# The add of x and the store of the result moved into the 1024-token stage, with y laid tokens by channels

## The chip, the cores and the metric

The kernel runs on one core of a Trainium2 chip. The metric is device time in microseconds of one execution. "Rows n" names a group of lines of the trace; ACTq and SPq are the sequencers' own rows, on which an issue of a transfer shows.

## What is computed

Input and output are 1 x 128 x 224 x 224, float32. The result is x + F(groupnorm(x)), where F is two transformer blocks one after the other, over windows of 7 x 7 pixels ("b") and over windows of 32 x 32 pixels ("g", seven by seven of them). Both have 4 heads of 32 channels:

```
def tblock(x, ...):
    net = mha(x, qkv_w, proj_w, proj_b, rel_table, rel_idx) + x
    net = layernorm(net, ln_g, ln_b)
    shortcut = net
    net = net @ fc1_w.T + fc1_b
    net = net @ fc2_w.T + fc2_b
    return net + shortcut

def unbind_win(x, wh, ww, H, W):
    C = x.shape[-1]
    x = x.reshape(-1, H // wh, W // ww, wh, ww, C).transpose(0, 5, 1, 3, 4, 2)
    return x.reshape(-1, H, W, C)

...
net = unbind_win(net.reshape(nb, h, w, ch), gh, gw, H, W).transpose(0, 3, 1, 2)
...
x = x + _L0_conv_ref(_gn(x), ...)
```

unbind_win reshapes without turning the axes back, so the second block's result goes into the image in a mixed order. Of one row of seven windows take the 7 x 1024 tokens with the window as the fast index, token m of window w at 7 m + w. Number q of them, q = 128 f + p, belongs to output channel p and to place f of a run of 56 pixels; the block's own channel c and the row of windows say which run, number 7 c + row.

## The kernel before

Four stages follow one another: setup (constants, weights, the statistics of x), the block stage (7 x 7 windows, its result in DRAM as net1), the 1024-token stage (`grid_stage`), and the last stage. In the 1024-token stage channels lie on the partitions and the 1024 tokens of a window along the free axis. It is written out as 51 bodies, w = -1 to 49 (`over`), of 32 steps. A step s handles one unit, 128 queries of one head: PE makes its scores, DVE adds the bias and takes the minimum (L1228), ACT takes the exponential one step later (L1162), PE transposes the probabilities three steps later (L1059), ACT copies the first half out of PSUM (L1153) and DVE the second (L1217), and PE multiplies them with the values (L1102). PE may write a half of `g_t_ps` again only once its copy is done (`pt_copied`).

The other products of a window share one PSUM bank, `g_m_ps`, and stand in a table written by hand, `GRID_TURNS` with `TURN_STEPS`: k, q and v of window w + 1, "mn" (the mean of w), "pj" (projection), "var" (variance) and "y" (fc1 and fc2 folded into one matrix `mlp_t`, applied to z). ACT reads k and q (L1121), v, the mean (L1132) and the variance (L1136, L1141: rstd by Ln and Exp); DVE reads pj (L1197, it makes z) and y (L1205). y of the window before has its two pieces at steps 0 and 2 for the first half of the tokens and at 18 and 20 for the second, and is read a step after.

rstd comes as 128 x 128 with four distinct rows. `spread_rstd` on SP's queue writes these to DRAM and loads them back spread over all partitions (L972, L977); DVE multiplies y by it (L1205), POOL adds the bias `out_b` by partition (L1279, `finish`), and SP stores `fin` to net2, a half window at a time (L937). SP's queue also carries, in the order of its body: the inverses of the row sums out and in (L945, L951), the tokens of window w + 2 (L459), the stacks of k and of q for the next window (L445, 16 transfers each), and the mean out and in (L959, L964). POOL splits k and q into high and low halves (L1269, L1271), squares z (L1286) and takes the mean off (L1302).

`last_stage` runs over 7 tiles. For each, SP loads 3584 KB of net2 (L1355), POOL loads as much of x (L1365), ACT mixes the seven windows' tokens (L1378), PE transposes 128 x 128 blocks (L1399), DVE adds the result to x (L1412), and ACT's queue stores (L1381). Rows and image have two buffers each.

Of the kernel before, what the change touches and what calls it, by code (L numbers as in the profile page):

```python
# [32 lines left out]
P = 128  # L33
# [41 lines left out]

STAT_COLS = 512
# [3 lines left out]
NCHUNK = HW * HW // CHUNK  # L80

# [56 lines left out]
def build(nc, x, w, out, net1, net2, inverses, token_rows):  # L138
# [4 lines left out]
    with ExitStack() as ctx:  # L143
        def sb(name, shape, dt=F32, on=ctx):
# [12 lines left out]
        out_b = {p: sb(f"out_b_{p}", [P, 1]) for p in "bg"}  # L157
        gbias = sb("gbias", [P, NH, GSPAN, GW])
# [3 lines left out]
                    qkv_t=qkv_t, proj_t=proj_t, mlp_t=mlp_t, proj_b=proj_b, out_b=out_b,  # L162
                    gbias=gbias, bbias=bbias)
        tokens = sb("tokens", [P, GT])
        tokens_in = ctx.enter_context(nc.semaphore("g_tokens_in"))
        with ExitStack() as early:
            first = block_buffers(nc, early)
            with ExitStack() as own:
                setup_stage(nc, own, x_flat, w, kept, first)
            with ExitStack() as own:  # L170
                block_stage(nc, own, x_flat, net1, net_flat, kept, first, tokens, tokens_in)
        with ExitStack() as own:
            grid_stage(nc, own, net1, net2, inverses, token_rows, kept, tokens, tokens_in)
        with ExitStack() as own:
            last_stage(nc, own, x_flat, net2, out_flat, kept)
# [14 lines left out]
def setup_stage(nc, own, x_flat, w, c, first):  # L190
# [21 lines left out]
    gm_t = {p: sb(f"gm_t_{p}", [P, P]) for p in "bg"}  # L212
    ps = own.enter_context(nc.psum_tensor("ps_setup", [P, 8, 512], F32))
# [14 lines left out]
    with nc.Block() as block:  # L228
# [95 lines left out]
        def _(t):  # L324
# [31 lines left out]

            t.wait_ge(bbias_loaded, 16)
# [14 lines left out]
        def _(v):  # L372
# [31 lines left out]
            for n, p in enumerate("bg"):  # L404
# [6 lines left out]
                link(v.tensor_scalar(c["proj_t"][p][:, :], c["proj_t"][p][:, :], proj_sum[p][:, 0:1], None, ALU.add))  # L411
            assert at == D_STATS - 1
# [4 lines left out]
            v.wait_ge(pe, 5)  # L417
# [3 lines left out]
            v.wait_ge(pe, 6)  # L421
# [13 lines left out]
D_STATS = 1 + 2 * 3 + 2 * 6 + 1  # L435
# [386 lines left out]
def grid_stage(nc, own, net1, net2, inverses, token_rows, c, tokens, tokens_in):  # L822
# [27 lines left out]
    rstd = sb("g_rstd", [P, HALF])  # L850
    y = sb("g_y", [P, HALF])
    fin = sb("fin", [P, 2, HALF])
# [24 lines left out]
    rstd_out, rstd_in = sem("g_rstd_out"), sem("g_rstd_in")  # L877
# [41 lines left out]
    INV_BLOCKS = P // SQUARE  # L919

# [4 lines left out]
    with nc.Block() as block:  # L925
        @block.sync
        def _(sp):
# [38 lines left out]
            def spread_rstd(v, half):  # L966

                n = count(v, half)
                sp.wait_ge(rstd_made, n)
                if positive(n - 1):  # L970
                    sp.wait_ge(rstd_in, 16 * (n - 1))
                sp.dma_start(token_rows[1, 0:HALF].rearrange("(a t) -> a t", a=TILE_COLS),  # L972
                             rstd_s[0:P:SQUARE, :]).then_inc(rstd_out, 16)
                sp.wait_ge(rstd_out, 16 * n)
                if positive(n - 1):
                    sp.wait_ge(taken["y"], n - 1)
                sp.dma_start(rstd[:, :], bass.AP(token_rows.tensor, GT, [[0, P], [1, HALF]])).then_inc(rstd_in, 16)  # L977

            def body(w, wh, p):
                if there(w - 1, NWIN):  # L980
                    spread_rstd(w - 1, 0)
                    inverse(w - 1, 1)
# [11 lines left out]
                if there(w - 1, NWIN):  # L994
                    spread_rstd(w - 1, 1)
                if there(w, NWIN):
                    inverse(w, 0)
# [12 lines left out]
        def _(t):  # L1010
            def product(w, p, turn_at, kind, half, v, piece, pieces):
# [27 lines left out]
                elif kind == "var":  # L1039
                    t.wait_ge(sq_made, count(v, half))  # L1040
                    n = HALF // TILE_COLS
                    for a in range(TILE_COLS):
                        mm = t.matmul(m_ps[SQUARE * a:SQUARE * (a + 1), 0:n], c["mean_w"][:, 0:SQUARE],
                                      sq[:, a * n:(a + 1) * n], start=True, stop=True)
                else:
                    mm = t.matmul(m_ps[:, to], mlp_t[:, :], z[:, to], start=True, stop=True)
# [67 lines left out]
        def _(a):  # L1114
            def read_bank(kind, half, v, p):
# [17 lines left out]
                elif kind == "var":  # L1133
# [5 lines left out]
                    if positive(n - 1):  # L1139
                        a.wait_ge(rstd_out, 16 * (n - 1))  # L1140
                    a.activation(rstd_s[:, :], lnv[:, :], ACT.Exp, scale=-0.5).then_inc(rstd_made, 1)  # L1141

            def body(w, wh, p):
                for s in range(UNITS):
# [11 lines left out]
                    if there(v, NWIN):  # L1156
                        n = v * UNITS + u
                        a.wait_ge(biased, n + 1)
                        if u == 0 and positive(v - 1):
# [3 lines left out]
                                     accum_out=row_sum[:, v % 2, u:u + 1]).then_inc(exp_done, 1)  # L1163
                    for _, kind, half, at in turns_at(w, s):
# [6 lines left out]
            over(a, body)  # L1171

        @block.vector
        def _(v_):
# [8 lines left out]
            def read_bank(kind, half, v, p):  # L1183
# [16 lines left out]
                elif kind == "y":  # L1200
                    v_.wait_ge(made["y"], n)
                    v_.wait_ge(rstd_in, 16 * n)
                    if positive(n - 1):
                        v_.wait_ge(fin_done, n - 1)
                    v_.tensor_tensor(y[:, :], m_ps[:, :], rstd[:, :], ALU.mult).then_inc(taken["y"], 1)  # L1205

            def body(w, wh, p):
                for s in range(UNITS):
# [25 lines left out]
                    for half in range(2):  # L1234

                        if s == WIN_STEPS[half] and there(w + 2, NWIN):
                            turn_tokens(w + 2, half)
                        if s == O_DONE[half] and there(w - half, NWIN):
# [20 lines left out]
        def _(g):  # L1259
# [28 lines left out]
            def body(w, wh, p):  # L1288
                if there(w - 1, NWIN):
                    finish(w - 1, 0)  # L1290
                if there(w + 1, NWIN):
                    split("k", 0, w + 1)
                    split("k", 1, w + 1)
                if there(w - 1, NWIN):
# [10 lines left out]
                if there(w + 1, NWIN):  # L1305
                    split("q", 1, w + 1)
                if there(w, NWIN):
# [6 lines left out]
def last_stage(nc, own, x_flat, net2, out_flat, c):  # L1314

    def sb(name, shape, dt=F32):
        return own.enter_context(nc.sbuf_tensor(name, shape, dt))  # L1320
# [4 lines left out]
    ROW = GN_ * GT  # L1325
    PIX = ROW // P
    TILES = GN_
    PIECES = GT // P
    rows = [sb(f"rows{p}", [P, GN_, GT]) for p in range(2)]
    mixed = sb("mixed", [P, 2, P, GN_])  # L1330
    img = [sb(f"img{p}", [P, P, PIX]) for p in range(2)]
    t_ps = own.enter_context(nc.psum_tensor("l_t_ps", [P, 4, 2, 512], F32))

    rows_in = [sem(f"l_rows_in{p}") for p in range(2)]
    img_in = [sem(f"l_img_in{p}") for p in range(2)]
    stored = [sem(f"l_stored{p}") for p in range(2)]
    mix_done = sem("l_mixed")
    turned = sem("l_turned")
    added = sem("l_added")
    net2_rows = bass.AP(net2.tensor, 0, [[ROW, P * GN_], [1, ROW]])  # L1340

    def over(eng, body):

        body(0, 0, 0)
        with eng.Fori(0, (TILES - 1) // 2) as i:  # L1345
            body(i * 2 + 1, i, 1)
            body(i * 2 + 2, i + 1, 0)

    with nc.Block() as block:
        @block.sync  # L1350
        def _(sp):
            def load(t, th, p):
                if positive(t - 1):
                    sp.wait_ge(mix_done, (t - 1) * PIECES)
                sp.dma_start(rows[p][:, :, :].rearrange("p w m -> p (w m)"),  # L1355
                             net2_rows[bass.ds(t * P, P), :]).then_inc(rows_in[p], 16)

            over(sp, load)

        @block.gpsimd  # L1360
        def _(g):
            def load(t, th, p):
                if positive(t - 1):
                    g.wait_ge(stored[p], 16 * th)
                g.dma_start(img[p][:, :, :].rearrange("p r t -> p (r t)"),  # L1365
                            x_flat[:, bass.ds(t * P * PIX, P * PIX)]).then_inc(img_in[p], 16)

            over(g, load)

        @block.scalar  # L1370
        def _(a):
            def body(t, th, p):
                a.wait_ge(rows_in[p], 16 * (th + 1))
                for k in range(PIECES):
                    n = t * PIECES + k
                    if positive(n - 1):
                        a.wait_ge(turned, n - 1)
                    a.activation(mixed[:, k % 2, :, :].rearrange("p m w -> p w m"),  # L1378
                                 rows[p][:, :, k * P:(k + 1) * P], ACT.Copy).then_inc(mix_done, 1)
                a.wait_ge(added, (t + 1) * PIECES)  # L1380
                a.dma_start(out_flat[:, bass.ds(t * P * PIX, P * PIX)],  # L1381
                            img[p][:, :, :].rearrange("p r t -> p (r t)")).then_inc(stored[p], 16)

            over(a, body)
            a.wait_ge(stored[0], 16 * ((TILES + 1) // 2))
            a.wait_ge(stored[1], 16 * (TILES // 2))

        @block.tensor
        def _(t_):
            def body(t, th, p):  # L1390
                for k in range(PIECES):
                    n = t * PIECES + k
                    t_.wait_ge(mix_done, n + 1)
                    if positive(n - 3):
                        t_.wait_ge(added, n - 3)
                    flat = mixed[:, k % 2, :, :].rearrange("p m w -> p (m w)")
                    for j in range(GN_):
# [59 lines left out]
```

## Time and profile before

| | us |
|---|---|
| median of 3 runs (4789.13 to 4795.7) | 4789.35 |
| the profiled execution's own time | 4791.61 |
| its span | 4790.0 |

The mean granted clock of TensorE over the span is 0.974 of full speed. In the page, each digit is the busy share of a fortieth of the span in tenths; the chain of waits is followed back from the last instruction; a line of the timeline has start, duration, engine, line, operation, output and inputs, and in brackets the idle time before it and what ended it. Of the span 4790.0 us, PE is busy for 4524.8, DVE for 4069.0, ACT for 3785.8 and POOL for 1301.6.

### The profile page before, as it was taken

Reading aid. Unit: us, or ns where it says so; the run is one execution under the profiler, and the core shown is the slowest. Engines: PE = TensorE matmul, PEld = TensorE weight load, DVE = VectorE, ACT = ScalarE, POOL = GpSimd, SP = SyncE. Lnnn points to the kernel's source line nnn. Section 1 sums busy time; section 2 is a strip of 40 time slices with the busy share of each in tenths; the row PEclk is TensorE's granted clock in tenths of the full one; section 3 lists DMA queues with packets and bytes.
Section 4 is the critical chain, followed back from the end, with each engine's and each line's share of the span. In section 5 each row is a group of like instructions: output and inputs, shape, how many; then the busy total and the mean of one; then the engine's idle time right before and its main releaser. Section 6 shows DMA issues by size and latency. Waiting matters only on the chain. (4 is left out here: it accounts for less than half of the span.)

```text
span 4790.0 us, 121306 instructions
## 1 busy us (share of the span) xinstructions
PE 4524.8 (94%) x46986; PEld 3158.4 (66%) x46986; DVE 4069.0 (85%) x6656; ACT 3785.8 (79%) x6727; POOL 1301.6 (27%) x967
## 2 busy tenths in 40 slices
PE   3999999997999999999999999999999999999943
PEld 2677777764666666666666666666666666666623
DVE  6888888885899889889988998998899889899923
ACT  1777777775888888888888888888888888888844
POOL 1555555552212212212221221222122122222100
PEclk7999999998999999999999999999999999999967
DMA  8666666652222222222222222222222222222178
GB/s 273 150 162 163 163 162 160 162 143 67 69 66 72 70 65 69 72 70 68 70 72 65 69 73 71 68 70 70 65 70 71 69 72 69 68 65 72 53 291 364
DMA packets 489568, 500.91 MB, mean 105 GB/s; under 512 B 271299, under 2 KB 390187, under 8 KB 486187
## 3 DMA queue, kind: packets, MB, share of 16 engines
q1 hardware_dynamic: 483176, 437.40, 34.3%
q10 hardware_dynamic: 4499, 30.09, 1.6%
q0 software_dynamic: 1328, 25.70, 1.3%
q8 instruction: 377, 6.18, 0.6%
q14 instruction: 188, 1.54, 0.1%
HBM read 209.14 MB, written 78.27 MB: 60 GB/s over the span
## 5 line engine op out<-in xcount | busy, mean ns | idle before, releaser
L1228 DVE CUSTOM_DVE_ANT_0 g_probs<-g_s_ps,gbias 128x1024 f32<-128x1024 f32 x1568 | 1904.0, 1214 | 21.5 <-PE g_s_ps L1079 18.6
L1162 ACT ACTIVATE g_probs<-g_probs,row_min 128x1024 f32<-128x1024 f32 x1568 | 1796.6, 1146 | 6.2 <-DVE row_min L1228 5.3
L1059 PEld LDWEIGHTS g_t_ps<-ident,g_probs 128*128 128x128 f32 x12544 | 1402.1, 141 | 419.5 <-issue 289.2
L1059 PE MATMUL g_t_ps<-ident,g_probs 128*128 128x128 f32 x12544 | 1672.6, 276 | 0.4 <-ACT g_probs L1162 0.2
L1217 DVE COPY g_probs_t<-g_t_ps 128x512 f32<-128x512 f32 x1568 | 1077.1, 687 | 336.0 <-PE g_t_ps L1059 333.3
L1153 ACT ACTIVATE g_probs_t<-g_t_ps 128x512 f32<-128x512 f32 x1568 | 933.5, 595 | 460.6 <-PE g_t_ps L1059 457.8
L1079 PE MATMUL g_s_ps<-g_kstack,g_qstack 128*128 128x512 f16 x3136 | 934.3, 380 | 7.9 <-DMA g_qstack<-g_ql 7.3
L1102 PE MATMUL g_o_ps<-g_probs_t,g_vals 128*32 128x256 f32 x12544 | 838.8, 385 | 0.4 <-DVE g_probs_t L1217 0.4
L1102 PEld LDWEIGHTS g_o_ps<-g_probs_t,g_vals 128*32 128x32 f32 x12544 | 327.9, 109 | 466.0 <-issue 268.5
L1279 POOL TENSOR_SCALAR fin<-g_y,out_b_g 128x512 f32<-128x512 f32 x98 | 153.5, 1566 | 802.6 <-issue 778.1
L1079 PEld LDWEIGHTS g_s_ps<-g_kstack,g_qstack 128*128 128x128 f16 x3136 | 306.9, 98 | 27.4 <-DMA g_qstack<-g_ql 7.6
L1286 POOL TENSOR_TENSOR g_sq<-g_z 128x512 f32<-128x512 f32 x98 | 102.1, 1042 | 762.1 <-DVE g_z L1197 762.1
L816 POOL TENSOR_SCALAR done_strip<-y,out_b_b 128x392 f32<-128x392 f32 x128 | 209.2, 1634 | 354.0 <-DVE y L779 269.1
L1162 ACT ACTIVATION_READ_ACCUMULATOR g_probs<-g_probs,row_min 128x1 f32 x1568 | 300.8, 192 | 0.0
L1024 PE MATMUL g_m_ps<-win,qkv_t_g 128*128 128x256 f32 x784 | 241.8, 391 | 15.4 <-DVE win L1181 12.1
L675 ACT ACTIVATE vals<-m_ps 64x512 f32<-64x512 f32 x128 | 75.7, 592 | 193.7 <-PE m_ps L596 193.7
L799 POOL TENSOR_TENSOR shifted<-score,row_max 128x784 f32<-128x784 f32 x128 | 195.0, 1523 | 95.5 <-DVE row_max L746 95.5
L1269 POOL CAST g_kh<-g_kq 128x512 f16<-128x512 f32 x98 | 59.9, 611 | 561.6 <-ACT g_kq L1121 561.6
L1024 PEld LDWEIGHTS g_m_ps<-win,qkv_t_g 128*128 128x128 f32 x784 | 144.2, 192 | 93.4 <-DVE g_y L1205 24.8
L1399 PE MATMUL l_t_ps<-ident,mixed 128*128 128x128 f32 x392 | 71.7, 344 | 126.4 <-ACT mixed L1378 73.7
L1269 POOL CAST g_qh<-g_kq 128x512 f16<-128x512 f32 x98 | 59.9, 611 | 452.5 <-ACT g_kq L1121 452.5
L807 POOL TENSOR_SCALAR res<-xn,proj_b_b 128x1568 f32<-128x1568 f32 x32 | 158.0, 4939 | 77.3 <-DVE xn L724 77.3
(155 smaller groups left out, 5569.9 us busy)
## 6 DMA issues: line engine op xcount, KB each, us to landing
stack<-parts SPq DMA_DIRECT2D x1024, 98.0 KB
chunk<-in_x SPq DMA_DIRECT2D x49, 512.0 KB, 8.1
strip<-in_x SPq DMA_DIRECT2D x32, 784.0 KB, 7.9
net<-done_strip SPq DMA_DIRECT2D x32, 784.0 KB, 4.4
tokens<-net SPq DMA_DIRECT2D x196, 128.0 KB, 2.8
g_kstack<-g_kh SPq DMA_DIRECT2D x392, 64.0 KB, 2.0
g_kstack<-g_kl SPq DMA_DIRECT2D x392, 64.0 KB, 2.0
g_res<-token_rows SPq DMA_DIRECT2D x49, 512.0 KB, 3.6
```

The costliest lines, as they stand in the source:

```text
L799: g.tensor_tensor(shifted[:, :, :], score[:, b, :, :], spread(row_max[:, b, :], 2, BT), ALU.subtract).then_inc(shift_done, 1)
L807: g.tensor_scalar(res[:, 1 - p, :], xn[:, 1 - p, 0:STRIP], c["proj_b"]["b"][:, 0:1], None, ALU.add).then_inc(res_made, 1)
L816: g.tensor_scalar(dst, y[:, b, :].rearrange("p (w r c) -> p w r c", r=BW, c=BW), c["out_b"]["b"][:, 0:1], None, ALU.add).then_inc(unit_don ...
L1024: mm = t.matmul(m_ps[:, to], qkv_t[:, at:at + P], win[1 - p][:, cols], start=True, stop=True)
L1059: mm = t.transpose(t_ps[:, k, m * P:(m + 1) * P], probs[:, u % BUFS, at:at + P], c["ident"][:, :])
L1079: mm = t.matmul(s_ps[:, b, k * 512:(k + 1) * 512], qstack[p][:, h, qt * P:(qt + 1) * P], kstack[p][:, h, k * 512:(k + 1) * 512], start=Tru ...
L1102: mm = t.matmul(o_ps[HD * h:HD * (h + 1), col:col + QG * P], vals[pv][:, kt, HD * h:HD * (h + 1)], probs_t[g % 2][:, h, kt, :], start=(kt ...
L1153: a.activation(probs_t[g % 2][:, h, 0:4, qi * P:(qi + 1) * P], t_ps[:, 0, :], ACT.Copy).then_inc(pt_copied[0], 1)
L1162: a.activation(of, of, ACT.Exp, bias=row_min[:, u % BUFS:u % BUFS + 1], scale=-1.0, accum_out=row_sum[:, v % 2, u:u + 1]).then_inc(exp_don ...
L1217: v_.tensor_copy(probs_t[g % 2][:, h, 4:8, qi * P:(qi + 1) * P], t_ps[:, 1, :].rearrange("p (k q) -> p k q", k=4)).then_inc(pt_copied[1], 1)
L1228: v_.tensor_tensor_reduce(probs[:, s % BUFS, :], s_ps[:, b, :], c["gbias"][:, h, at:at + GW, :].rearrange("p r c -> p (r c)"), 1.0, 3.0e38 ...
L1279: g.tensor_scalar(fin[:, half, :], y[:, :], c["out_b"]["g"][:, 0:1], None, ALU.add).then_inc(fin_done, 1)
```

## The change

- y is computed with tokens on the partitions: z is the stationary operand, four pieces of 128 columns for each half (`product`). The variance's product takes its columns in another order, so that a transpose of `rstd_s` on DVE (`turn_rstd`, at steps 2 and 20) gives rstd by partition. `spread_rstd` and its two transfers for each half are gone. DVE multiplies y straight into `fin`, and POOL adds `out_row`, the bias laid along the free axis, in place. `out_row` is made once in the setup by one more product and two more operations of DVE.
- net2 holds tokens by channels, in the mixed order, in rows of 512 bytes.
- In windows 1 to 4 of each row of windows but the first, ACT's queue carries two slabs of 16 channels of the row of windows before: at step 5 (and 19) it issues four loads from net2, 1792 pieces of 64 bytes each, and one load of x, 2048 pieces of 224 bytes; POOL adds them (`add_slab`); at step 15 (and 29) it issues the store. That makes 48 slabs, 6 of the 7 rows of windows.
- `last_stage` has the seventh row only: x for it is loaded in body 49 into the space of `gbias` (four transfers of 32 channels), the rows come in four transfers from the queues of SP and ACT, DVE adds, and four stores go out. PE and POOL have nothing to do there.

The diff, its core:

```diff
+def pixels(flat, row, c0, n):
+    return bass.AP(flat.tensor, (c0 * GN_ + row) * PIX, [[HW * HW, P], [GN_ * PIX, n], [1, PIX]])
+
+def mixed_rows(net2, row, f0, nf, c0, n):
+    return bass.AP(net2.tensor, (row * ROW_TOKENS + f0 * P) * P + c0, [[P, P], [P * P, nf], [1, n]])
...
+            link(v.tensor_scalar(diag[:, :], ident[:, :], c["out_b"]["g"][:, 0:1], float(P), ALU.mult, ALU.mult))
...
+            link(v.tensor_copy(c["out_row"][:, :], ps[:, 5, P:2 * P]))
...
+    RSTD_STEP = [2, 20]
+    LAST_X_STEP = 8
+    SLAB_LOAD, SLAB_STORE = [5, 19], [15, 29]
...
-                dst = net2[:, bass.ds(w * GT + half * HALF, HALF)]
-                sp.dma_start(dst, fin[:, half, :]).then_inc(stored[half], 16)
+                row, col = w // GN_, w % GN_
+                dst = bass.AP(net2.tensor, (row * ROW_TOKENS + half * HALF * GN_ + col) * P,
+                              [[GN_ * P, P], [P * GN_ * P, QT // 2], [1, P]])
+                sp.dma_start(dst, fin[:, half, :, :]).then_inc(stored[half], 16)
...
-            def spread_rstd(v, half):
...
-                sp.dma_start(rstd[:, :], bass.AP(token_rows.tensor, GT, [[0, P], [1, HALF]])).then_inc(rstd_in, 16)
...
-                    mm = t.matmul(m_ps[:, to], mlp_t[:, :], z[:, to], start=True, stop=True)
+                    for m in range(to.start, to.stop, P):
+                        mm = t.matmul(m_ps[:, m:m + P], z[:, m:m + P], mlp_t[:, :], start=True, stop=True)
...
+            def load_slab(n):
+
+                row, c0 = n // SLABS, n % SLABS * SLAB_C
+                if n % SLABS == 0:
+                    for half in range(2):
+                        a.wait_ge(stored[half], 16 * GN_ * (row + 1))
+                if positive(n):
+                    a.wait_ge(slab_stored, 16 * n)
+                for f0 in range(0, PIX, SLAB_F):
+                    a.dma_start(slab[:, f0:f0 + SLAB_F, :],
+                                 mixed_rows(net2, row, f0, SLAB_F, c0, SLAB_C)).then_inc(slab_in, 16)
+                a.dma_start(slab_x[:, :, :], pixels(x_flat, row, c0, SLAB_C)).then_inc(slab_in, 16)
+
+            def store_slab(n):
+                a.wait_ge(slab_added, n + 1)
+                a.dma_start(pixels(out_flat, n // SLABS, n % SLABS * SLAB_C, SLAB_C),
+                             slab_x[:, :, :]).then_inc(slab_stored, 16)
...
+                    for k in range(2):
+                        if slab_of(w, k) is not None and s == SLAB_LOAD[k]:
+                            load_slab(slab_of(w, k))
+                        if slab_of(w, k) is not None and s == SLAB_STORE[k]:
+                            store_slab(slab_of(w, k))
...
-                    v_.tensor_tensor(y[:, :], m_ps[:, :], rstd[:, :], ALU.mult).then_inc(taken["y"], 1)
+                    v_.tensor_tensor(fin[:, half, :, :], m_ps[:, :].rearrange("p (m c) -> p m c", c=P),
+                                     spread(rstd_t[:, ::SQUARE], 2, P), ALU.mult).then_inc(taken["y"], 1)
...
+            def add_slab(n):
+                g.wait_ge(slab_in, 16 * SLAB_LOADS * (n + 1))
+                g.tensor_tensor(slab_x[:, :, :], slab_x[:, :, :], slab[:, :, :].rearrange("p f c -> p c f"),
+                                ALU.add).then_inc(slab_added, 1)
```

ACT's instructions in body 8 of the 1024-token stage, steps 3 to 7, before: each pair is a step's copy out of `g_t_ps` and its exponential; then the read of k and of the mean.

```order
L1153 ACTIVATE g_probs_t<-g_t_ps 128x4x128
L1162 ACTIVATE g_probs,g_row_sum<-g_probs,row_min 128x1024
L1153 ACTIVATE g_probs_t<-g_t_ps 128x4x128
L1162 ACTIVATE g_probs,g_row_sum<-g_probs,row_min 128x1024
L1153 ACTIVATE g_probs_t<-g_t_ps 128x4x128
L1162 ACTIVATE g_probs,g_row_sum<-g_probs,row_min 128x1024
L1121 ACTIVATE g_kq<-g_m_ps 128x512
L1153 ACTIVATE g_probs_t<-g_t_ps 128x4x128
L1162 ACTIVATE g_probs,g_row_sum<-g_probs,row_min 128x1024
L1132 ACTIVATE g_mean_s<-g_m_ps 128x256
```

The same steps with the change:

```order
L1206 ACTIVATE g_probs_t<-g_t_ps 128x4x128
L1215 ACTIVATE g_probs,g_row_sum<-g_probs,row_min 128x1024
L1159 DMA g_slab<-net 128x14x16 x4
L1161 DMA g_slab_x<-in_x 128x16x56
L1206 ACTIVATE g_probs_t<-g_t_ps 128x4x128
L1215 ACTIVATE g_probs,g_row_sum<-g_probs,row_min 128x1024
L1174 ACTIVATE g_kq<-g_m_ps 128x512
L1206 ACTIVATE g_probs_t<-g_t_ps 128x4x128
L1215 ACTIVATE g_probs,g_row_sum<-g_probs,row_min 128x1024
L1185 ACTIVATE g_mean_s<-g_m_ps 128x256
```

The five issues of a slab stand between step 5's exponential and step 6's copy; nothing else in ACT's order moved.

DVE in the same stage at steps 20 and 21, before (a step is a copy out of `g_t_ps` and the bias with its minimum, which shows as two rows of ISA):

```order
L1217 COPY g_probs_t<-g_t_ps 128x4x128
L1228 ISA g_probs,row_min<-g_s_ps,gbias 128x1024
L1228 ISA row_min 128x1
L1217 COPY g_probs_t<-g_t_ps 128x4x128
L1228 ISA g_probs,row_min<-g_s_ps,gbias 128x1024
L1228 ISA row_min 128x1
L1205 TENSOR_TENSOR g_y<-g_m_ps,g_rstd 128x512
L1217 COPY g_probs_t<-g_t_ps 128x4x128
```

The same steps with the change:

```order
L1292 COPY g_probs_t<-g_t_ps 128x4x128
L1303 ISA g_probs,row_min<-g_s_ps,gbias 128x1024
L1303 ISA row_min 128x1
L1280 STREAM_TRANSPOSE g_rstd_t<-g_rstd_s 128x128
L1292 COPY g_probs_t<-g_t_ps 128x4x128
L1303 ISA g_probs,row_min<-g_s_ps,gbias 128x1024
L1303 ISA row_min 128x1
L1271 TENSOR_TENSOR fin<-g_m_ps,g_rstd_t 128x512
L1292 COPY g_probs_t<-g_t_ps 128x4x128
```

One instruction more, the transpose of rstd, stands a step ahead of the read of y, and y is read into `fin`.

## Rows read from the trace of the kernel before

**Rows 1.** The page: busy tenths in 40 equal slices of the span.

```profile
PE   3999999997999999999999999999999999999943
DMA  8666666652222222222222222222222222222178
```

**Rows 2.** By stretches: us, PE, PEld, DVE, ACT, POOL busy (instructions), clock, DMA share, GB/s.

```profile
1203.80:4495.20 3291.40, 3290.26 (x30269) 2275.18 (x30268) 2961.77 (x5075) 2809.94 (x5030) 691.83 (x611) 1.00 0.27 69
2464.50:2534.50 70.00, 69.98 (x646) 48.39 (x645) 63.01 (x109) 59.76 (x108) 14.71 (x13) 1.00 0.27 70
4588.10:4790.00 201.90, 71.67 (x392) 57.35 (x392) 58.99 (x56) 95.87 (x56) 3.81 (x7) 0.69 0.92 382
```

**Rows 3.** The chain that ended last, in order of time: start us, us, what.

```profile
4699.88 24.44 DMA img<-in_x
```

**Rows 4.** DMA issues: out<-in, queue, count, KB each, median us from issue to landing.

```profile
net<-fin SPq DMA_DIRECT2D x98, 256.0 KB, 2.4
rows<-net SPq DMA_DIRECT2D x7, 3584.0 KB, 22.5
g_qstack<-g_ql SPq DMA_DIRECT2D x386, 64.0 KB, 2.0
```

**Rows 5.** The same view of two stretches, of small and of large pieces.

```profile
2547.25:2549.75 2.50, 2.50 (x31) 1.64 (x33) 2.50 (x5) 2.50 (x5) 1.19 (x2) 1.00 1.14 179
4590.00:4640.00 50.00, 19.45 (x112) 15.23 (x112) 16.93 (x16) 27.28 (x16) 0.00 (x0) 0.70 0.99 421
```

**Rows 6.** Single lines of DVE and POOL: count, duration ns min/median/max, first and last start.

```profile
L1412 DVE TENSOR_TENSOR img<-l_t_ps,img x56: 1076/1091/1096, 4610.2 to 4778.4; 128x896 f32<-128x896 f32 x56
...
L1181 DVE STREAM_TRANSPOSE win<-tokens x98: 670/706/712, 1113.2 to 4423.7; 128x512 f32<-128x512 f32 x98
...
L1251 DVE STREAM_TRANSPOSE g_inv_t<-g_row_inv x98: 211/211/214, 1174.9 to 4565.5; 128x32 f32<-128x32 f32 x98
...
L1302 POOL TENSOR_TENSOR g_res<-win,g_res x49: 2366/2377/2392, 1176.1 to 4527.8; 128x1024 f32<-128x1024 f32 x49
```

**Rows 7.** The tail of the 1024-token stage, timeline: start us, us, engine, line, operation.

```profile
4578.19 2.08 PE L1046 MATMUL g_m_ps<-g_z,mlp_t_g 128*128 128x256 f32 x4 [0.48 <-ACT g_lnv L1136]
4583.20 0.69 DVE L1205 TENSOR_TENSOR g_y<-g_m_ps,g_rstd 128x512 f32<-128x512 f32 x1 [7.42 <-DMA g_rstd<-token_rows]
```

**Rows 8.** Groups by line on PE: busy, mean ns | idle.

```profile
L1024 PE MATMUL g_m_ps<-win,qkv_t_g 128*128 128x256 f32 x784 | 241.8, 391 | 15.4 <-DVE win L1181 12.1 <-ACT g_kq L1121 2.2
L1028 PE MATMUL g_m_ps<-qkv_t_g,win 128*128 128x128 f32 x784 | 105.4, 278 | 1.5 <-ACT g_kq L1121 0.7 <-ACT g_vals L1127 0.7
```

**Rows 9.** SP's queue and PE at a window's end and start, timeline.

```profile
2528.69 0.59 SPq L445 DMA_DIRECT2D g_qstack<-g_ql  x1
...
2533.56 0.59 PE L1079 MATMUL g_s_ps<-g_kstack,g_qstack 128*128 128x512 f16 x2
...
2545.95 2.48 SPq L459 DMA_DIRECT2D tokens<-net  x4
```

**Rows 10.** ACT and its queue while the stages begin, timeline.

```profile
5.91 12.69 ACTq L258 DMA_DIRECT2D qkv_t_g<-in_g_qkv_t  x1
...
1127.89 0.60 ACT L1127 ACTIVATE g_vals<-g_m_ps 128x512 f32<-128x512 f32 x1 [2.16 <-PE g_m_ps L1028]
1127.90 0.61 ACTq L445 DMA_DIRECT2D g_qstack<-g_qh  x1
...
1135.93 0.60 ACT L1127 ACTIVATE g_vals<-g_m_ps 128x512 f32<-128x512 f32 x1 [7.44 <-issue]
```

**Rows 11.** ACT and PE within one window, timeline.

```profile
2504.71 1.15 ACT L1162 ACTIVATE g_probs<-g_probs,row_min 128x1024 f32<-128x1024 f32 x1
...
2505.91 1.09 PE L1059 MATMUL g_t_ps<-ident,g_probs 128*128 128x128 f32 x8
2506.60 0.60 ACT L1153 ACTIVATE g_probs_t<-g_t_ps 128x512 f32<-128x512 f32 x1 [0.65 <-PE g_t_ps L1059]
...
2507.70 1.04 PE L1059 MATMUL g_t_ps<-ident,g_probs 128*128 128x128 f32 x8
```

More of the change, by code:

```diff
@@ L434 @@
 BIAS_BANKS = (0, 1, 6, 7)
-D_STATS = 1 + 2 * 3 + 2 * 6 + 1
+D_DIAG = 1 + 2 * 3 + 2 * 6 + 1
+D_STATS = D_DIAG + 2
 D_GROUPVAR = D_STATS + 4
@@ L819, in _, with grid_stage @@
             over(g, body)
-def grid_stage(nc, own, net1, net2, inverses, token_rows, c, tokens, tokens_in):
+def grid_stage(nc, own, x_flat, net1, net2, out_flat, inverses, token_rows, c, tokens, tokens_in, last_x_in):
     def sb(name, shape, dt=F32):
@@ L849, in grid_stage @@
     rstd_s = sb("g_rstd_s", [P, HALF // TILE_COLS])
-    rstd = sb("g_rstd", [P, HALF])
-    y = sb("g_y", [P, HALF])
-    fin = sb("fin", [P, 2, HALF])
+    rstd_t = sb("g_rstd_t", [P, HALF // TILE_COLS])
+    fin = sb("fin", [P, 2, QT // 2, P])
+    slab = sb("g_slab", [P, PIX, SLAB_C])
+    slab_x = sb("g_slab_x", [P, SLAB_C, PIX])
     s_ps = own.enter_context(nc.psum_tensor("g_s_ps", [P, 2, GT], F32))
@@ L1237, in body @@
                             turn_tokens(w + 2, half)
+                        if s == RSTD_STEP[half] and there(w - 1, NWIN):
+                            turn_rstd(w - 1, half)
                         if s == O_DONE[half] and there(w - half, NWIN):
@@ L1311, in _, with last_stage @@
             over(g, body)
-def last_stage(nc, own, x_flat, net2, out_flat, c):
-    def sb(name, shape, dt=F32):
-        return own.enter_context(nc.sbuf_tensor(name, shape, dt))
+def last_stage(nc, own, net2, out_flat, img, img_in):
     def sem(name):
         return own.enter_context(nc.semaphore(name))
[L1325 to L1338, printed above, removed]
-    added = sem("l_added")
[L1340 to L1347, printed above, removed]
+    rows = own.enter_context(nc.sbuf_tensor("rows", [P, PIX, P], F32))
+    LOADS = PIX // SLAB_F
+    GROUPS = P // LAST_C
+    rows_in = [sem(f"l_rows_in{k}") for k in range(LOADS)]
+    added = sem("l_added")
+    stored = [sem(f"l_stored{k}") for k in range(2)]
@@ L1349, in last_stage, with store @@
     with nc.Block() as block:
+        def store(eng, k, done):
+            eng.wait_ge(added, LOADS - 1 + k + 1)
+            eng.dma_start(pixels(out_flat, GN_ - 1, k * LAST_C, LAST_C),
+                          img[:, k * LAST_C:(k + 1) * LAST_C, :]).then_inc(done, 16)
         @block.sync
         def _(sp):
[L1352 to L1368, printed above, removed]
+            for k in range(0, LOADS, 2):
+                f0 = k * SLAB_F
+                sp.dma_start(rows[:, f0:f0 + SLAB_F, :],
+                             mixed_rows(net2, GN_ - 1, f0, SLAB_F, 0, P)).then_inc(rows_in[k], 16)
@@ L1370, in _ @@
+            for k in range(0, GROUPS, 2):
+                store(sp, k, stored[0])
+            sp.wait_ge(stored[0], 16 * GROUPS // 2)
         @block.scalar
         def _(a):
[L1372 to L1397, printed above, removed]
-                        at = (j % 4) * P
-                        mm = t_.transpose(t_ps[:, k % 4, j // 4, at:at + P], flat[:, j * P:(j + 1) * P], c["ident"][:, :])
-                    mm.then_inc(turned, 1)
-            over(t_, body)
+            for k in range(1, LOADS, 2):
+                f0 = k * SLAB_F
+                a.dma_start(rows[:, f0:f0 + SLAB_F, :],
+                            mixed_rows(net2, GN_ - 1, f0, SLAB_F, 0, P)).then_inc(rows_in[k], 16)
@@ L1404, in _ @@
+            for k in range(1, GROUPS, 2):
+                store(a, k, stored[1])
+            a.wait_ge(stored[1], 16 * GROUPS // 2)
         @block.vector
         def _(v):
[L1406 to L1412 removed]
@@ L1414, in _, with add @@
-            over(v, body)
+            def add(k, c0, n):
+                part = img[:, c0:c0 + n, k * SLAB_F:(k + 1) * SLAB_F]
+                new = rows[:, k * SLAB_F:(k + 1) * SLAB_F, c0:c0 + n].rearrange("p f c -> p c f")
+                v.tensor_tensor(part, part, new, ALU.add).then_inc(added, 1)
+            v.wait_ge(img_in, 16 * GROUPS)
+            for k in range(LOADS):
+                v.wait_ge(rows_in[k], 16)
+                if k + 1 < LOADS:
+                    add(k, 0, P)
+                else:
+                    for g in range(GROUPS):
+                        add(k, g * LAST_C, LAST_C)
```

94 lines of the change are left out of this document (57 added, 37 removed).

## The prediction

> **What bounds the kernel now.** I read the page first: the digits of PE stand at 9 from the tenth slice to the thirty-eighth and fall to 4 and 3 in the last two, where the DMA digits rise from 2 to 7 and 8 [rows 1]. So there are two bounds, and I took the busy time by stretches to separate them [rows 2]. From 1203.8 to 4495.2 us lie 47 windows of the 1024-token stage, 70.0 us each, with PE busy for 3290.3 of 3291.4 us at the full clock: it waits for nobody. In one window DVE is busy for 63.0 us, ACT for 59.8 and POOL for 14.7 of 70.0, and the DMA share is 0.27. After 4588.1 us the last stage takes 201.9 us at a DMA share of 0.92 and 382 GB/s. The chain of waits shows the same: near its end it goes through a load of x of 24.4 us [rows 3]. Seven tiles of 3584 KB are loaded as rows, as many as x, and as many stored [rows 4].
>
> The change takes six sevenths of those bytes into a stage whose DMA engines are mostly free, and pays for it on ACT, whose instructions PE waits for. The sum is a fixed gain minus a cost that recurs 48 times.
>
> **The last stage.** Removed: 201.9 us. Put in its place: one row of windows. A packet's price comes from two stretches: in 2547.25 to 2549.75 us, where 128-byte pieces of net1 are loaded, the engines move 179 GB/s, so 128 x 16 / 179 = 11.4 ns per packet and engine; in 4590 to 4640 us, with pieces of 28672 bytes, 421 GB/s, so 1090 ns [rows 5]. The line through both is 6.6 ns plus 0.038 ns per byte: an estimate of 9 ns for 64 bytes, 15 for 224, 26 for 512. The row's loads are 56 x 128 packets of 512 bytes, 448 per engine: 11.7 us, and 2.4 us to land, as for net<-fin [rows 4]. DVE adds 896 elements in 1.09 us [rows 6], so the third load's 1792 take 2.2 and the first 32 channels of the fourth 0.6: 16.9 us to the first store. The stores are 16384 packets of 224 bytes, 1024 per engine: 15.5 us, and 2.4 to land. Sum 34.8 us, gain 201.9 - 34.8 = **167 us**. Bounds: with 11.4 ns for a stored packet 31, with 26 ns 46 us. The strided row of the add is covered by either.
>
> The Trainium skill (DMA: Bandwidth & Descriptors, Specifications) asks for at least 512 bytes for line rate and says that below it the engine does a read-modify-write. The rows show a price that grows with bytes; if each 224-byte store cost two such passes, the sum would be 15 us higher.
>
> **The tail of the 1024-token stage.** Before, the last rstd goes out to DRAM and back: y starts at 4583.20, having waited for g_rstd [rows 7]. Now DVE turns it in 0.3 us and y waits for its product, which ends at 4580.27: 2.9 us saved. But x for the last row is loaded in the same tail, in 4 transfers of 4096 packets, beside the round trip of the inverses; this may delay it by as much. I take 0, bounds -3 and +4.
>
> **The small edits.** y's product is 4 pieces of 128 columns instead of 2 of 256; PE's rows for v, which already has that form, and for 256 columns show 278 ns and 391 ns each [rows 8], and PE's total of both is the same columns: 0. DVE gets a transpose of 128 x 128 per half: between 0.21 us for 32 columns and 0.71 for 512 [rows 6], 0.3 us, 98 times. DVE has 7 us free in a window; all shown it is 30 us, hidden it is 0. I take 3, since PE's queue holds work. The multiply has the same size and takes the same 0.69 us [rows 7]. On POOL a slab's add of 896 elements costs 2.1 us by the 2.38 for 1024 [rows 6], twice, in a window where POOL has 55 us free. It stands behind a split and ahead of the square that var needs, so if a slab is late the square is late, then var, rstd and y. SP loses two round trips per window. The setup's extra row product is about 1 us on DVE and PE. Together **+4**.
>
> **The slabs: traffic.** Each is 7168 packets of 64 bytes, and 2048 of 224 bytes in and out: per engine (448 x 9 + 256 x 15) / 1000 = 7.9 us, twice in 70 us, on top of a share of 0.27. There is room. The load is issued at step 5 or 19 and POOL wants it after the split at step 10 or 24, five steps of 2.19 us = 11 us later; the transfers need 6 us and 2 to land. The store follows at 15 or 29, and the next load waits for it 4 or 8 steps later. The tightest neighbour is qstack: its last issue starts at 2528.69, takes 0.59 and lands after 2.0 us, at 2531.3, and the first scores that read it start at 2533.56 [rows 4, 9]; the second slab's store puts 1.9 us of packets beside it. It fits, with little left.
>
> **The slabs: ACT.** This decides. ACT's sequencer issues 4 + 1 transfers in one go behind an exponential. It overlaps with the exponential that runs: at 1127.89 an activation and at 1127.90 an issue start together, and the next activation starts at 1135.93, behind the twelfth issue, having been idle for 7.44 us [rows 10]. How long may such a burst (B) be? An exponential starts at 2504.71; the next copy starts 1.89 us later, at 2506.60, ends at 2507.20, and PE's transposes, which need its bank, start at 2507.70: 1.89 + 0.50 = 2.4 us [rows 11]. Beyond 2.4 us PE waits, and as PE has no idle time each us is lost. At the first burst ACT has also a read of k and the mean to do in the next two steps; I add 0.3 us, 24 times, 7 us.
>
> No row has an issue of 1792 or 2048 packets. Nearest is the issue of tokens, 1024 packets each: 4 in 2.48 us, 0.6 each, where issues of 32 rows cost 0.59 as well [rows 9]. So the low end is a flat price: 0.4 + 4 x 0.6 = 2.8 us. The high end is a price per packet: 9216 x 2.48 / 4096 = 5.6 us. I take the middle, 4.2, because one row is compatible with both: 48 x (4.2 - 2.4) + 7 = **93 us**, ends 26 and 161. A store alone (0.4 to 1.2 us) is under 2.4 and free.
>
> **Sum:** 4791.6 - 167 + 0 + 4 + 93 = 4722 us against the profiled execution, which stands 2.3 us above the median of the runs: **4720 us**.
>
> **Rivals.**
> *A, flat issue.* B = 2.8 to 3.4 us. For it: 0.59 us for few packets and 0.6 for 1024. Against: 1792 is outside what is shown. 4791.6 - 167 + 4 + 26 = 4655. The Trainium skill (DMA: Bandwidth & Descriptors, Anatomy of one DMA) states this rule: many descriptors can be emitted before their cost shows. By that rule alone the time would be this one.
> *B, price per packet.* 5.6 us: 4791.6 - 167 + 4 + 161 = 4790, no difference.
> *C, slower: the queue holds ACT.* At 5.91 us an issue of 128 rows holds ACT's queue for 12.69 us, with the DMA engines full [rows 10]. If the queue takes no more until most of a slab's packets are gone, B is the first issue and the transfer itself, 0.4 + (448 x 9 + 128 x 15) / 1000 = 6.4 us, and the time 4791.6 - 167 + 4 + 48 x 4.0 + 7 = 4828; single holds as long as that row's would cost far more. It decides from B = 5.9 on. Against it: tokens' 256 packets per engine went out at 0.6 us per issue with the engines over 1.1 busy [rows 5, 9], and 576 per engine is only twice that.
> *D, contention.* The slab's packets delay qstack or the inverses beyond their 2 us of margin: 1 to 2 us in each of 24 windows on top, about 4755.
> *E, the change does less than it says.* The last stage's short stores cost twice: 4735.
>
> **How the numbers follow.** Chances: forecast 0.40, A 0.32, B 0.09, C 0.11, D 0.05, E 0.03. The measurement can tell about 0.2%, 10 us, from no change. Faster is forecast, A, D and E, 0.80; the same is B, 0.09; slower is C, 0.11. The range runs from 4640, A with a burst of 2.5 us, to 4810, B and the near side of C; outside lie C's far side and a flat price with a shorter last stage.
>
> **What would show it.** The ACT queue's issues of g_slab: 5 of them in 4 us (A: under 3; C: over 5.9, with single ones of several us). The period of windows with slabs 3.5 to 4 us above the 70.0 of those without; PE's transposes waiting for ACT's copy just behind steps 5 and 19 and nowhere else. The last stage at 35 us from the first row load, with stores at half of it. The tail unchanged within 4 us. I am wrong if the windows without slabs change too (then it is DVE's transpose or y), if POOL waits at the slab's add past step 15, or if the last stage's stores run far under 200 GB/s.

## The result, and the profile after

| | before | with the change |
|---|---|---|
| median, us | 4792.52 (4 runs, 4789.13 to 4795.71) | 4938.39 (4 runs, 4934.33 to 4945.58) |
| ratio [95% interval] | 1 | 1.0306 [1.0288, 1.0324] |
| profiled execution, own time (span) | 4791.61 (4790.0) | 4945.58 (4943.5) |

The change is slower by 3.1%. Its four executions lie within 11 us, and a variant below that was executed once is read only where it differs by more. The page of the changed kernel, its busy tenths and clock by slices:

```profile
PE   3999999988999998998999989998999989999895
DVE  6888888877988877897779877897789877887785
ACT  1777777766888777887778777887778777877783
PEclk7999999998999999999999999999999999999997
DMA  7666666642222344324442455225442454234435
```

Against [rows 1] the two slices of the last stage with an idle PE are gone, and PE, DVE and ACT now show dips from slices 14 to 16 on, in groups, where the DMA digits rise from 2 to 4 and 5: the windows with slabs. The mean, read once per window (first and last start in the row), gives the length of the stage; the rows of the kernel before and of the change:

```profile
L1132 ACT ACTIVATE g_mean_s<-g_m_ps x49: 378/384/384, 1152.6 to 4510.5; 128x256 f32<-128x256 f32 x49
```

```profile
L1185 ACT ACTIVATE g_mean_s<-g_m_ps x49: 382/384/387, 1155.6 to 4823.0; 128x256 f32<-128x256 f32 x49
```

48 windows took 3357.9 us and take 3667.4: 309.5 more. The last stage fell from 201.9 us [rows 2] to 39.5 (4903.99 to 4943.5, rows below), 162.4 less. Of the rest, 3.0 us stand ahead of the first mean, which is no more than chance (in the variants below it starts anywhere from 1150.9 to 1163.8 us), and 3.4 between the last mean and the last stage (77.6 us before, 81.0 now). 309.5 - 162.4 + 3.0 + 3.4 = 153.5 us, the difference of the spans.

So the saving came as forecast and the stage gave back nearly twice as much. One burst, with what waits for it, is the second slab of the first window that has slabs (ACT and its queue, timeline):

```profile
1747.66 1.15 ACT L1215 ACTIVATE g_probs<-g_probs,row_min 128x1024 f32<-128x1024 f32 x1
1747.67 1.40 ACTq L1159 DMA_DIRECT2D g_slab<-net  x2
1748.72 0.19 ACT L1215 ACTIVATION_READ_ACCUMULATOR g_probs<-g_probs,row_min 128x1 f32 x1
1749.10 2.70 ACTq L1159 DMA_DIRECT2D g_slab<-net  x2
1751.83 1.35 ACTq L1161 DMA_DIRECT2D g_slab_x<-in_x  x1
1753.23 0.60 ACT L1206 ACTIVATE g_probs_t<-g_t_ps 128x512 f32<-128x512 f32 x1 [4.33 <-issue]
```

And the first slab of that window (ACT, its queue, SP's queue and PE):

```profile
1709.66 1.32 ACTq L1159 DMA_DIRECT2D g_slab<-net  x2
...
1710.88 4.60 SPq L502 DMA_DIRECT2D tokens<-net  x4
1711.01 3.62 ACTq L1159 DMA_DIRECT2D g_slab<-net  x2
...
1714.65 3.07 ACTq L1161 DMA_DIRECT2D g_slab_x<-in_x  x1
...
1717.77 0.60 ACT L1206 ACTIVATE g_probs_t<-g_t_ps 128x512 f32<-128x512 f32 x1 [6.93 <-issue]
...
1718.51 1.94 PE L1094 MATMUL g_t_ps<-ident,g_probs 128*128 128x128 f32 x8 [5.74 <-ACT g_probs_t L1206]
```

Two things are to be seen. The five issues hold ACT's sequencer for 5.5 us here and 8.1 us there, while the exponential they overlap lasts 1.15. And once PE has stood for 5.7 us, its eight transposes take 1.94 us, where they take 1.04 or 1.09 in [rows 11]. The chain of waits has the sum for the first (view of the waits):

```profile
PE g_t_ps L1094 <- ACT g_probs_t L1206: 197.6, 48, 6.7
```

48 waits, one for each slab, 4.1 us in the mean, none elsewhere. The second is the clock, in the stretch of four windows with slabs and one after them (us, then busy us of PE, PEld, DVE, ACT and POOL, clock, DMA share, GB/s):

```profile
1705.00:2022.00 317.00, 283.11 (x2504) 193.53 (x2497) 245.65 (x423) 228.85 (x411) 75.89 (x60) 0.95 0.51 88
```

There the granted clock is 0.95 in the mean, that is 1.00 with pieces at half (1.2 GHz instead of 2.4), where the same stage has 1.00 in [rows 2]. Over the whole stage, from the first mean to the last, it is 0.97:

```profile
1155.60:4823.00 3667.40, 3459.35 (x31254) 2385.32 (x31252) 3049.51 (x5275) 2864.85 (x5135) 795.41 (x669) 0.97 0.38 74
```

Over the 24 windows the bursts last 7.4 us in the mean at step 5 and 5.6 at step 19; the single issues 0.4, 0.9, 1.6, 1.7 and 1.8 us.

### The profile page after: what moved, and what is told of

Its sections match the earlier page's. It is cut to its first block and busy times, and to the rows that moved or that the text cites. A ratio compares the mean times of both kernels' runs of the same rounds, so it can differ in the third digit from the quotient of the medians.

```text
span 4943.5 us, 120952 instructions
## 1 busy us (share of the span) xinstructions
PE 4558.9 (92%) x46988; PEld 3170.0 (64%) x46988; DVE 4056.5 (82%) x6707; ACT 3685.6 (75%) x6671; POOL 1388.3 (28%) x1008
## 3 DMA queue, kind: packets, MB, share of 16 engines
q10 hardware_dynamic: 577059, 77.81, 11.3%
## 5 line engine op out<-in xcount | busy, mean ns | idle before, releaser
L1094 PE MATMUL g_t_ps<-ident,g_probs 128*128 128x128 f32 x12544 | 1715.7, 281 | 198.2 <-ACT g_probs_t L1206 197.6
L1094 PEld LDWEIGHTS g_t_ps<-ident,g_probs 128*128 128x128 f32 x12544 | 1427.8, 143 | 615.1 <-issue 514.7
L1114 PE MATMUL g_s_ps<-g_kstack,g_qstack 128*128 128x512 f16 x3136 | 954.5, 387 | 7.8 <-DMA g_qstack<-g_ql 7.2
L1137 PE MATMUL g_o_ps<-g_probs_t,g_vals 128*32 128x256 f32 x12544 | 863.8, 394 | 0.4 <-DVE g_probs_t L1292 0.4
L1353 POOL TENSOR_TENSOR fin<-fin,out_row 128x512 f32<-128x512 f32 x98 | 125.5, 1280 | 888.1 <-DVE fin L1271 888.1
L798 DVE TENSOR_TENSOR probs<-expd,row_inv 128x784 f32<-128x784 f32 x128 | 172.6, 1348 | 4.7 <-PE m_ps L669 0.4
```

Of the source, the lines that this page charges most:

```text
L798: v.tensor_tensor(probs[:, 1 - b, :, :, 0:BT].rearrange("p n h m -> p h n m"), expd[:, 1 - b, :, :].rearrange("p (h n) m -> p h n m", h=NH ...
L1094: mm = t.transpose(t_ps[:, k, m * P:(m + 1) * P], probs[:, u % BUFS, at:at + P], c["ident"][:, :])
L1114: mm = t.matmul(s_ps[:, b, k * 512:(k + 1) * 512], qstack[p][:, h, qt * P:(qt + 1) * P], kstack[p][:, h, k * 512:(k + 1) * 512], start=Tru ...
L1137: mm = t.matmul(o_ps[HD * h:HD * (h + 1), col:col + QG * P], vals[pv][:, kt, HD * h:HD * (h + 1)], probs_t[g % 2][:, h, kt, :], start=(kt ...
```

## The experiments

All edits are made on the changed kernel, 9 and 10 on top of 2. "Stage" is the first to the last mean, as above; the run without slabs is what the others are measured against.

**1. No slabs.**

```diff
-SLAB_WINS = (1, 2, 3, 4)
-NSLAB = (GN_ - 1) * SLABS
+SLAB_WINS = ()
+NSLAB = 0
```

> Leaves out the slabs: six sevenths of the output stay unwritten; the last row's stage and the new form of y stay. Theory 1 (all of the loss comes from the slabs in their 24 windows, 12 us each): every window takes 70.3 us and the time is about 4943 - 295 = 4650 us. Theory 2 (the new form of y, DVE's transpose or the last stage carry a good part of it): it stays above 4700 us.

Measured: 4651.05 us, ratio 0.9702 [0.9686, 0.9718]. The stage:

```profile
L1185 ACT ACTIVATE g_mean_s<-g_m_ps x49: 379/383/384, 1155.8 to 4529.8; 128x256 f32<-128x256 f32 x49
```

3374.0 us: 293.4 of the change's 309.5 are the slabs', and 16.1 come from the rest of it, in every window alike (70.3 us against 70.0).

**2. The same transfers, one issue a step.** j is the number of the load; j = 4 is x.

```diff
-                        if slab_of(w, k) is not None and s == SLAB_LOAD[k]:
-                            load_slab(slab_of(w, k))
+                        if slab_of(w, k) is not None and 0 <= s - SLAB_LOAD[k] < SLAB_LOADS:
+                            load_slab(slab_of(w, k), s - SLAB_LOAD[k])
```

> The five loads of a slab are issued one a step, at steps 5 to 9 and 19 to 23, all else as in the change. Theory 1 (the issues hold ACT because they come back to back): each issue takes 0.4 to 1 us, PE never waits for ACT's copy, windows with slabs take 70.3 to 71 us and the time is 4650 to 4670 us. Rival (the packets themselves disturb the stage, by contention with stacks, tokens and inverses): windows with slabs stay above 75 us and the time above 4770 us.

Measured: 4653.21 us, ratio 0.9705 [0.9688, 0.9721]: as without slabs, though all packets move. ACT's queue in the first window with slabs, and the same stretch by busy time:

```profile
1713.86 0.39 ACTq L1160 DMA_DIRECT2D g_slab<-net  x1
...
1715.72 0.37 ACTq L1160 DMA_DIRECT2D g_slab<-net  x1
...
1722.64 0.38 ACTq L1163 DMA_DIRECT2D g_slab_x<-in_x  x1
```

```profile
1705.00:2022.00 317.00, 315.64 (x2934) 218.96 (x2930) 285.01 (x496) 268.59 (x481) 83.35 (x68) 1.00 0.52 96
```

An issue of 1792 or 2048 packets costs 0.37 to 0.40 us in the mean if it stands alone (x's at step 9, behind four others, 0.51), less than I had even for the flat price. The stage takes 3374.0 us, to the tenth as without slabs. PE is busy for 315.6 of 317 us at the full clock beside a DMA share of 0.52. The rival of contention falls.

**3. Nine shorter issues back to back,** of 7 x 128 packets and x's 2048.

```diff
-                for f0 in range(0, PIX, SLAB_F):
+                for f0 in range(0, PIX, 7):
```

> The same packets of a slab in eight loads of 7 x 128 pieces and one of x, back to back as in the change. If an issue has a flat price the burst grows by 4 x 0.4 to 0.6 us, to 7.5 us at step 19 (5.6 before) and the time by some 90 us. If the queue takes packets at the pace at which the engines drain them, the burst stays within 0.5 us of 5.6 (step 19) and 7.4 us (step 5), and the time within 20 us of the change.

Measured: 4983.01 us (one run). The bursts grow by 0.6 us at step 5 (to 8.0) and 0.45 at step 19 (to 6.05), PE's waits to 223.1 us in all, the stage by 40 and the time by 45. Four more issues at a flat price would have been 1.6 us or more. The queue theory holds in the main, with a remainder for each issue; the growth at step 5 lies just outside what it allowed (0.5 us), and its bound of 20 us on the time was too narrow.

**4 to 6. Fewer of the loads,** then x's, back to back; what is left out of a slab is zero.

```diff
-                for f0 in range(0, PIX, SLAB_F):
+                for f0 in range(0, 1 * SLAB_F, SLAB_F):
```

> Only the first of the four loads of a slab is issued, then x's (the other three quarters of each slab are zeros, so the result is wrong there): 240 packets per engine instead of 576. Queue theory: the second issue takes under 1 us, the burst is 1.3 to 1.6 us, below the 2.4 us that PE bears; windows with slabs take 70.3 to 70.7 us and PE's clock stays at 1.00 there; about 4655 us. If x's issue has a price of its own (1.8 us in the change wherever it stands), the burst is 2.2 us.

> Two of the four loads of a slab, then x's, back to back (the other half of each slab is zeros): 352 packets per engine. By the change's own issues the burst is 0.4 + 0.9 + 1.6 = 2.9 to 3.2 us; PE waits for what is over 2.4 us, 0.5 to 0.8 us, 48 times, and with so short a stop the clock stays at 1.00: 25 to 40 us over the 4651 without slabs. If each stop has a fixed price in clock, over 80 us.

> Three of the four loads, then x's (a quarter of each slab is zeros): 464 packets per engine. Burst 4.3 us at step 19 and 5 to 6 at step 5, PE waits 2 and 3 us: 48 x 2.5 = 120 us over 4651; and if the clock falls after stops of 2 to 3 us as it did after those of 5 us, 40 to 50 us more.

| run | packets per engine | burst, step 5 / 19, us | PE's waits for ACT's copy, us | PE's busy time in the stage over that without slabs, us | mean clock in the stage | stage over that without slabs, us | time, us |
|---|---|---|---|---|---|---|---|
| one load | 240 | 1.3 / 1.5 | none | 0.05 | 1.00 | 0.2 | 4651.2 |
| two loads | 352 | 3.1 / 3.2 | 36.9 | 8.2 | 1.00 | 46.8 | 4696.56 |
| three loads | 464 | 5.0 / 4.5 | 115.0 | 54.9 | 0.99 | 170.2 | 4829.92 |
| the change | 576 | 7.4 / 5.6 | 197.6 | 95.9 | 0.97 | 293.4 | 4938.39 |
| nine issues | 576 | 8.0 / 6.05 | 223.1 | 110.3 | 0.96 | 333.7 | 4983.01 |

The waits of two loads, three loads and nine issues are these rows:

```profile
PE g_t_ps L1094 <- ACT g_probs_t L1206: 36.9, 41, 2.3
```

```profile
PE g_t_ps L1094 <- ACT g_probs_t L1206: 115.0, 48, 3.3
```

```profile
PE g_t_ps L1094 <- ACT g_probs_t L1206: 223.1, 48, 6.8
```

Waits follow 48 x (B - 2.4), with B the mean of the two: 35, 113, 196 and 222 us. What stands beside them is PE's own work, which takes longer: by 8 us with waits up to 2.3 us, 55 with waits up to 3.3, 96 with waits up to 6.7. With two loads that isn't the clock:

```profile
1153.70:4574.50 3420.80, 3371.74 (x31254) 2338.40 (x31253) 3044.84 (x5275) 2860.77 (x5136) 795.80 (x669) 1.00 0.36 76
```

The clock is full there, and where the 8 us come from no run tells. From three loads on most of it is the clock. With one load x's issue takes 1.0 us in the mean, so it has no price of its own of 1.8. Two loads came 5 us above what was expected of them, three loads 9 us.

**7. The first burst at step 8.**

```diff
-    SLAB_LOAD, SLAB_STORE = [5, 19], [15, 29]
+    SLAB_LOAD, SLAB_STORE = [8, 19], [15, 29]
```

> As the change, with the first burst at step 8 instead of 5. There SP's queue no longer loads tokens beside it (its issue of four took 4.6 us beside the burst, 2.5 alone). Theory (both queues are held by the same engines' backlog): the first burst falls from 7.4 to 5.6 us, as the second, PE waits 1.8 us less and keeps more of its clock, and the time falls by 24 x 2 to 24 x 3 us, to some 4870 to 4895. If the length of the first burst has to do with what ACT does next, nothing changes.

Measured: 4858.9 us (one run), 80 less than the change. The burst falls from 7.4 to 5.1 us, below the one at step 19, and PE's waits to 135.5 us.

```profile
PE g_t_ps L1094 <- ACT g_probs_t L1206: 135.5, 48, 5.1
```

On SP's queue the four issues of tokens last 2.5 us again, where beside the 24 bursts of the change they last 4.0 in the mean. So each queue is held longer when both have packets for the same engines. The gain is larger than expected because the burst fell below 5.6 us and PE bears more at step 8: of the stage's 86.7 us, 62.1 are waits, where 24 x 1.8 = 43 were expected, and 24.6 are PE's faster work. At step 8 PE waits 2.3 us behind a burst of 5.1, so it bears 2.75; at steps 5 and 19 of the change it is 2.36. That the tokens are what lengthened the burst is argued from the rows of both queues; no run moved the tokens and left the burst at step 5.

**8. The same bytes in half the packets.**

```diff
-                    a.dma_start(slab[:, f0:f0 + SLAB_F, :],
-                                 mixed_rows(net2, row, f0, SLAB_F, c0, SLAB_C)).then_inc(slab_in, 16)
+                    a.dma_start(slab[:, f0:f0 + SLAB_F, :].rearrange("p (a b) c -> p a (b c)", b=2),
+                                 mixed_rows(net2, row, f0, SLAB_F // 2, c0 // 32 * 32, 2 * SLAB_C)).then_inc(slab_in, 16)
```

> As the change, back to back, but each load takes 7 x 128 pieces of 128 bytes where it took 14 x 128 of 64: the same bytes and half the packets (it takes 32 channels of half the tokens, so the result is wrong there). If packets hold the queue: the loads cost 0.6 to 0.7 us each behind the first, as those of 7 x 128 pieces in the run with nine issues, the burst is 3.6 to 4 us at step 19, PE waits 1.2 to 2.5 us and the time is 4740 to 4790 us. If bytes hold it: 5.6 us and about 4940.

Measured: 4720.53 us (one run), some 20 us below the expected span. Bursts 3.6 and 3.7 us, PE's waits 61.5 us (48 x 1.25 = 60), and the clock 0.987 over the span as in the spread run. Packets hold the queue, not bytes: there are 352 per engine, as with two loads, whose burst is 3.1 us. The stage is 69.8 us over that without slabs: the waits and, at a clock of 1.00, 8.3 us of PE's work, as with two loads.

```profile
PE g_t_ps L1094 <- ACT g_probs_t L1206: 61.5, 48, 3.1
```

**9. Spread, and DVE's transpose a step earlier.**

```diff
-    RSTD_STEP = [2, 20]
+    RSTD_STEP = [1, 19]
```

> The spread issues, and DVE's transpose of rstd one step earlier (1 and 19 instead of 2 and 20). In the spread kernel a window takes 70.3 us where the kernel before has 70.0. Theory: at step 2 DVE has the reciprocal, its transpose and rstd's transpose, y is read 0.3 us later and PE's next product waits for the bank; moved, the windows take 70.0 us and the time falls by 48 x 0.3 = 15 us, to about 4638. Rival: the 0.3 us are PE's own, from the four short pieces of y; then the windows stay at 70.3 and the time at 4653.

Measured: 4636.56 us, ratio 0.9673 [0.966, 0.9686], the best of all and faster than both kernels. The stage:

```profile
L1187 ACT ACTIVATE g_mean_s<-g_m_ps x49: 379/384/384, 1158.6 to 4518.5; 128x256 f32<-128x256 f32 x49
```

3359.9 us, 14.1 less than without slabs and 2.0 more than before. So the 0.3 us a window, in the windows without slabs too, were the place of a 0.31 us transpose, not y's short pieces and not DVE's load.

**10. x of the last row later.**

```diff
-    LAST_X_STEP = 8
+    LAST_X_STEP = 18
```

> The spread issues with the earlier transpose, and x of the last row issued at step 18 of the last body instead of 8, behind the last Exp. Theory: beside the inverses' round trip it delays att by 6 us (11.9 us of idle time before it where the kernel before has 5.7), so moved it gives 6 us back, and the last stage waits for x 2 to 6 us longer: 4632 to 4638 us against 4637. Rival: x is on the path of the last stage at once and costs its whole 12 us there: 4643.

Measured on top of run 9: 4639.16 us, ratio 0.9683 [0.9667, 0.9699]; against 4636.56 that can't be told apart. `g_att`, the attention result times the inverses of the row sums, waits 5.8 us again instead of 11.8, but the last mean to the last stage is 80.6 us as before (80.7): the delay is moved. ACT's queue, held by the 4 x 4096 packets, now ends the stage last:

```profile
4579.89 12.49 ACTq L1229 DMA_DIRECT2D gbias<-in_x  x4
4592.84 8.45 ACTq L1432 DMA_DIRECT2D rows<-net  x2
```

The last stage takes 44.2 us instead of 39.3, as the issues of its rows are held for 8.45 us too. The 6 us didn't come back, and the cost on the path is 4.9 us, not 12: both theories missed.

## Why the prediction was wrong

The profiled execution was forecast at 4722 us and took 4945.6. Term by term:

| term | forecast, us | measured, us |
|---|---|---|
| last stage, saved | 167 | 162.4 |
| PE's waits at 48 bursts | 86 + 7 | 197.6 |
| PE's own work, slower behind them | none | 95.8 |
| DVE's transpose, the setup and all else | 4 | 16.1 + 3.0 |
| tail of the 1024-token stage | 0 | 3.4 |

Of the 223.6 us between forecast and measurement the waits are 105, the slower work 96, and all the rest 23.

**The burst's length is the step that failed.** I took 4.2 us, between 2.8 and 5.6, from tokens' four issues. It was 6.5 in the mean. Both ends had one price for every issue; the runs show two. An issue alone costs 0.37 us, with 1792 packets as with 2048. Behind others it goes by the packets: 1.6 us for 1792, 0.6 to 0.9 for 896, of 64 or of 128 bytes. Tokens' 4096 packets showed 0.6 us an issue, and I read this as compatible with a flat price or a price per packet; in rows 10 I had an issue held for 12.69 us with the engines full, and gave that mechanism a chance of 0.11 because it needs a backlog. It is what happened, milder than there. That rival had B = 6.4 and 4828 us. Its B met the mean of 6.5 partly by luck: in the burst shown first the 64-byte packets moved at 11.3 ns each per engine (448 in 5.05 us) where it had 9, and ACT was free before the last had moved (x lands 6.4 us in the median after its issue starts, the issue lasting 1.8). Its time misses the slower work too. I also left out that SP's tokens stand at step 5; at step 8, without them, the same burst is 5.1 us (run 7).

The Trainium skill (DMA: Bandwidth & Descriptors, Anatomy of one DMA — SWDGE (gpsimd) path) says that many descriptors can be emitted before their cost shows. It says so of transfers that GpSimd issues, and rival A carried it over to ACT's queue. There a single transfer agrees with it (0.37 us for 2048 packets); the third and later of a row don't (1.6 us).

**How much PE bears** was right: 2.4 us from rows 11, and 48 x (B - 2.4) gives the waits of four runs within 2 us. The 7 us for the reads behind the first burst didn't show: PE bears 2.36 us at step 5 and at step 19.

**The clock was missing.** I counted each us of waiting as one us. The waits of the change also left PE at the half clock for a while, and its work took half as much again on top (95.8 us on 197.6; some 8 us of it may be what two loads show at the full clock). [Rows 2] had the last stage's 0.69 in a stretch in which PE is idle two thirds of the time, so a cost of this kind was to be had from the rows.

**The last stage** was forecast at 34.8 us. Its rows:

```profile
4903.99 1.39 SPq L1420 DMA_DIRECT2D rows<-net  x2
4903.99 1.68 ACTq L1430 DMA_DIRECT2D rows<-net  x2
4911.94 12.83 DVE L1441 TENSOR_TENSOR gbias<-gbias,rows 128x1792 f32<-128x1792 f32 x7 [12.09 <-DMA rows<-net]
4922.29 4.21 SPq L1413 DMA_DIRECT2D out<-gbias  x2
4923.14 8.21 ACTq L1413 DMA_DIRECT2D out<-gbias  x2
```

The add of 1792 elements with a stride of 128 takes 3.2 us and not 2.2, so DVE and not the loads sets the first store, 18.3 us after the start (16.9 forecast); the stores and their landing take 21.2 (17.9). With 2.4 us to land, a stored 224-byte packet cost 18 ns per engine where I had 15, not twice that: rival E and a doubled price for the read-modify-write fall.

**The tail** stayed in its bounds: x's loads hold `g_att` back (11.9 us of idle time before it, 5.7 in the kernel before), the rstd that needs no trip to DRAM gives 2.9 back, and 3.3 of the 3.4 us are found.

**The small edits.** "PE's queue holds work" was to hide DVE's 0.3 us. At the steps where the shared bank waits for y it hid nothing (run 9), and the sign that the prediction named for it showed: the windows without slabs changed too, from 70.0 to 70.3 us. y's four pieces cost nothing, as forecast, and so did the POOL adds (2.56 us each, forecast 2.1): no add had POOL standing for its slab.

Contention (D) fell with run 2. The sign was wrong because of one number (with 197.6 us of waits and no loss of clock the sum is 4826, slower already), and the sum's shape, a fixed gain against 48 times a small cost, was what made it so sensitive.

## What to carry to other kernels

Price a row of transfers from the issuing engine's queue by the packets already on their way, not by the number of issues: one issue a step was free, five in a row held ACT for 6.5 us each time. A mean of free time (ACT had 10 us in 70) says nothing about one gap; find how long the waiting engine can bear a stop, and put no more than that in one place. When the bound engine is TensorE, a stop can also cost clock behind it: 48 stops of 1.3 us (run 8) cost 8 us beyond their length, 48 of 4.1 us cost 96. So cutting a long stop into short ones should be worth more than its length.

## What the runs showed of the hardware

- An issue of a transfer on ACT's queue lasts 0.37 us with 1792 or 2048 packets if the queue is empty; in the means of the change the third and fourth of a row last 1.6 us for 1792 packets of 64 bytes (14 ns per packet and engine), and those of 896, of 64 or of 128 bytes, 0.6 to 0.9 us. The engines are busy meanwhile (a DMA share of 1.20 from 1749.10 to 1751.80 us); whether they or the making of the packets set that pace, no run tells.
- The issues of ACT's and SP's queue last longer beside each other: four issues of tokens 4.0 us in the mean beside a burst (4.6 in the window shown) and 2.5 alone, and the burst 7.4 us beside them and 5.1 without, three steps later.
- With waits of PE up to 2.3 us (two loads) its mean clock over the stage was 1.00; with 48 waits up to 3.3 us, 2.4 in the mean (three loads), it was 0.99 and PE's work took 55 us longer; with 48 up to 6.7 us, 4.1 in the mean (the change), 0.97 and 96 us longer.
